# An fp32 instead of a bf16 row of column numbers in the one-hot compare of the message stage

## The chip, the core and the metric

The kernel runs on one core of one Trainium2 chip. The metric is the device time of one execution in microseconds, the median over several executions. The core has five engines that run their own instruction streams and meet through semaphores: TensorE (PE; its weight loads are shown as PEld), VectorE (DVE), ScalarE (ACT), GpSimd (POOL) and SyncE (SP).

## The reference

A graph network of two layers on 12,500 nodes with 96 features and 412,500 edges, which are sorted by target node. Cut to what matters:

```python
h = relu(layernorm(x))                               # (12500, 96)
# layer 0: a message per edge, batch-normalised over the edges, summed by target
edge_feat = mlp(edge_attr, W_edge, ...)              # (412500, 96)
message = mlp(concat([h[src], h[dst], edge_feat]), W_msg, ...)
x = x + segment_sum(message, dst) + mlp(h, W_node, ...)
# layer 1: graph convolution with the same edges
h = relu(layernorm(x))
t = (h @ W_gcn); features = segment_sum(t[src] * norm, dst)
x = x + relu(features @ W1 + b1) @ W2 + b2
```

`mlp` is a product, a relu, and a normalisation by mean and variance over all rows. The sums of layer 1 run over the same edges as those of layer 0.

## The kernel before, in words

**Stages.** The kernel first normalises the nodes and makes tables of h times two parts of W_msg (`a_tab`, `b_tab`) in DRAM, then the statistics of the edge features (to about 800 us of the profiled execution), then the messages of layer 0 (about 830 to 4300 us), then the node update and the sums of layer 1. The change lies in the message stage.

**The message stage** has 806 steps of 512 edges (four tiles of 128). In each step GpSimd issues four indirect gathers, which fetch the rows of `a_tab` at the 4 x 128 source nodes into one of four places of `gbuf` (line 1006); every sixth step has its rows from an earlier stage in a table of their own, which SyncE loads (line 1015), so GpSimd issues nothing for it. SyncE also loads edge attributes, targets and the rows of `b_tab`. TensorE multiplies the attributes (line 1060, the edge product) and forms the rest of the message input (line 1093); VectorE adds the gathered rows to it (line 1106); ScalarE applies the relu (line 1113); TensorE sums the messages by target with a one-hot (line 1125), and VectorE adds the window to the node sums (lines 1138, 1139). Every engine runs its own list of these, with the steps staggered (`msgs.run` and `msgs.earlier`): in its round i VectorE adds the gathered rows of step i-2 and then goes on to the compares for round i+1.

**What holds a gather back.** Before its first gather of step n GpSimd waits for the addition of step n-4, and for the sum of step n-6; before its second for the edge product of step n-1; before its third for the message product of step n-3 (function `gather`). These waits are constants known beforehand.

**Work for layer 1 inside the message stage.** Beside the messages the stage counts, for 100 groups of 21 edge tiles, which source nodes go to which target slots: matrices that layer 1 later multiplies with its node table. The number of a source node is split into its upper bits, which together with the target slot make a key (0 to 587), and its lower 7 bits (0 to 127); both lie as fp32 numbers, one per partition, in `keys` and `lows` (function `early_keys`). For each of the 2100 tiles VectorE makes two one-hots (function `early_onehots`): line 1176 compares a row of 588 column numbers in fp16, `iota_ke`, with the key and writes 588 bf16 columns; line 1177 compares a row of 128 column numbers with the lower bits and writes 128 bf16 columns to `low_e`. TensorE multiplies the two (line 1188, `early_counts`), ScalarE writes the counts as fp8 (line 1201), and once per group, every eight steps, ScalarE issues the store of a matrix of 1568 KB to `adj_tab`. A step has two or three such tiles, 21 in eight steps. Four buffers of each one-hot are in use; VectorE waits for the product four tiles back.

**Tables of column numbers.** GpSimd writes `iota_p`, 0 to 127 in fp32 in each partition, in the first stage. At the start of the message stage VectorE converts the row of 588 numbers to fp16 (line 1460) and `iota_p` to bf16 as `iota_le` (line 1462). `iota_p` is in use in this stage also for the one-hot of the targets (line 1081). In layer 1 there is a like compare with a bf16 row of its own (line 2036), and one of `iota_p` in fp32 with a scalar per partition, `grel` (line 2109, `group_parts`).

Of the kernel before, what the change touches and what calls it, by code (L numbers as in the profile page):

```python
# [14 lines left out]
BF16 = mybir.dt.bfloat16  # L15
# [3 lines left out]
ALU = mybir.AluOpType  # L19
# [8 lines left out]
P = 128  # L28
# [85 lines left out]
def gnn_kernel(nc, d, a, out):  # L114
# [4 lines left out]
    with ctx:  # L119
        ctx.enter_context(nc.allow_non_contiguous_dma(reason="short rows of node tables and parameters"))  # L120

        def sb(name, shape, dt=FP32):
            return ctx.enter_context(nc.sbuf_tensor(name, shape, dt))
# [3 lines left out]
        def sem(name):  # L127
            stage_sems.append(nc.alloc_semaphore(name))
            return stage_sems[-1]
# [38 lines left out]
        iota_p = sb("iota_p", [P, P])  # L168
# [52 lines left out]
        x_flat = x_all[:, :, :].rearrange("p t c -> p (t c)")  # L221
# [89 lines left out]
        with nc.Block() as block:  # L311
            @block.sync
            def _(sp):
                for q in range(GQ):
                    sp.dma_start(x_all[:, quarter(q), :], a["x"][:, quarter(q), :]).then_inc(l_x[q], 16)
                sp.dma_start(wab[:, 0:C], a["W_msg"][0:C, :]).then_inc(l_wab, 16)
                sp.dma_start(we_f, a["W_edge"]).then_inc(l_we, 16)
                sp.dma_start(src_i[:, :], a["src"]).then_inc(l_src, 16)
                sp.dma_start(dst_i, a["dst"]).then_inc(l_dst, 16)
                sp.dma_start(wab[:, C:2 * C], a["W_msg"][C:2 * C, :]).then_inc(l_par, 16)  # L320
                sp.dma_start(wnode[:, :], a["W_node"]).then_inc(l_par, 16)
                sp.dma_start(w3[:, :], a["W_msg"][2 * C:3 * C, :]).then_inc(l_par, 16)
                sp.dma_start(bm_row[:, :], a["b_msg"]).then_inc(l_par, 16)
                for j, name in enumerate(("b_node", "g_node", "beta_node", "b_edge", "g_edge", "beta_edge", "g_msg", "beta_msg")):
                    sp.dma_start(par[:, j:j + 1], a[name].rearrange("a c -> c a")).then_inc(l_par, 16)
                for c in range(NCH):
                    sp.wait_ge(n_a, c + 1)
                    sp.dma_start(a_rows[c], abuf[c % 4]).then_inc(o_a[c % 4], 16)
                for b in range(4):
                    sp.wait_ge(o_a[b], 16 * len(range(b, NCH, 4)))  # L330
                sp.wait_ge(c_pool, 14)
                sp.dma_start(a_tab[N:N + 1, :], negrow[:, :]).then_inc(o_pad, 16)
                sp.wait_ge(l_src, 16)
                sp.wait_ge(l_dst, 16)
                sp.wait_ge(l_par, 16 * 12)
                sp.wait_ge(o_pad, 16)
# [596 lines left out]
        HB = KW // 2  # L933
# [3 lines left out]
        X5 = X3 + KW  # L937
# [5 lines left out]
        low_e = wide_rows[:, :, :, :].rearrange("p b t c -> p (b t c)").bitcast(BF16).rearrange("p (b f) -> p b f", b=4)  # L943

        def key_e(n):
            return key_homes[n % 4 // 2].bitcast(BF16)[:, n % 2 * KW:(n % 2 + 1) * KW]

        iota_ke = x_flat[:, X5:X5 + HB].bitcast(F16)
        iota_le = x_flat[:, X5 + HB:X5 + HB + P // 2].bitcast(BF16)
        keys = rstd[:, 0:2 * GT].rearrange("p (b j) -> p b j", b=2)  # L950
        lows = mean[:, 0:2 * GT].rearrange("p (b j) -> p b j", b=2)
        hi_e = sdeg[:, 0:GT].bitcast(I32)
# [8 lines left out]
        n_oh = sem("early_oh")  # L961
# [107 lines left out]
        def onehot_T(dve, i, k):  # L1069
            if msgs.absent(i, k):  # L1070
                return
            dve.wait_ge(d_land[k % 2], (i * (MT // 2) + k // 2 + 1) * 16)
            dve.wait_ge(m_mm.sem, m_mm.at(MT * i + k - 2))
            dve.tensor_scalar(lhs[C:P, k % 2, :], dstbc[C:P, k % 2, :], winid[C:P, bass.ds(MT * i + k, 1)],  # L1074
                              None, ALU.is_equal).then_inc(ohT_ok.sem, 1)
# [53 lines left out]
        def add_window(dve, i, k):  # L1129
            if msgs.absent(i, k):  # L1130
                return
            base = dve.value_load(base_i[:, bass.ds(MT * i + k, 1)], min_val=0, max_val=N - 1)
            dve.wait_ge(s_mm.sem, s_mm.at(MT * i + k))
            dve.wait_ge(s_add.sem, s_add.at(MT * i + k - 1))
            if MT * i + k == 0:
                dve.wait_ge(m0, 2)
            cols = sT[0:C + 1, bass.ds(base, W)]
            dve.tensor_tensor(cols, cols, ps_s(k)[:, 0:W], ALU.add)
            dve.tensor_tensor(msum, msum, ps_s(k)[0:C, W:W + C], ALU.add).then_inc(s_add.sem, 1)  # L1139


        def early_tile(k, place):

            e, m = k // EARLY, k % EARLY
            j = GT * m // EARLY + place
            if not 0 <= e < NE or j >= GT * (m + 1) // EARLY:
                return None
            return e, j, e * GT + j

        def early_keys(dve, k):  # L1150

            if k >= SV or k % EARLY or k // EARLY >= NE:
                return
            e = k // EARLY
            src, at = src_e[:, d.early[e], :], e * 4
            steps = 0

            def link(ins):
                nonlocal steps
                steps += 1  # L1160
                ins.then_inc(n_v, 1)
                dve.wait_ge(n_v, at + steps)

            link(dve.tensor_scalar(hi_e, src, 7, None, ALU.logical_shift_right))
            link(dve.scalar_tensor_tensor(keys[:, e % 2, :], hi_e, float(SLOT), rel_e[:, e, :], ALU.mult, ALU.add))
            link(dve.tensor_scalar(two_e, src, P - 1, None, ALU.bitwise_and))
            link(dve.tensor_copy(lows[:, e % 2, :], two_e))

        def early_onehots(dve, k, second):
            tile = early_tile(k, second)  # L1170
            if tile is None:
                return
            e, j, n = tile
            if n >= 4:
                dve.wait_ge(n_mm, n - 3)
            dve.tensor_scalar(key_e(n), iota_ke, keys[:, e % 2, j:j + 1], None, ALU.is_equal)  # L1176
            dve.tensor_scalar(low_e[:, n % 4, :], iota_le, lows[:, e % 2, j:j + 1], None, ALU.is_equal).then_inc(n_oh, 1)  # L1177

        def early_counts(pe, k, second):
            tile = early_tile(k, second)  # L1180
# [209 lines left out]
        with nc.If(windowed):  # L1390
            with nc.Block() as block:
# [61 lines left out]
                @block.vector  # L1453
                def _(dve):
                    for x in (ohT_ok, w_ok, m_pre, s_add):
                        x.start(dve)
                    dve.memset(acc[:, :, :], 0.0).then_inc(acc0, 1)
                    dve.wait_ge(acc0, 1)
                    dve.wait_ge(n_iota, 1)
                    dve.tensor_copy(iota_ke, iota_e).then_inc(n_rel, 1)  # L1460
                    dve.wait_ge(n_rel, 1)
                    dve.tensor_copy(iota_le, iota_p[:, :])
                    dve.wait_ge(n_first, 1)
                    for b in range(STREAMS):
                        gs = d.early[b * NEB:(b + 1) * NEB]
                        ins = dve.tensor_tensor(rel_e[:, b * NEB:b * NEB + len(gs), :], dst_e[:, gs[0]:gs[-1] + 1, :],
                                                bank[8 - STREAMS + b][:, 0:len(gs) * GT].rearrange("p (n j) -> p n j", j=GT), ALU.subtract)
                    ins.then_inc(n_rel, 1)
                    dve.wait_ge(n_rel, 2)
                    early_keys(dve, 0)  # L1470
                    for place in range(PER_STEP):
                        early_onehots(dve, 0, place)
                    def step(i, k):
                        add_window(dve, *msgs.earlier(i, k, 5))
                        add_gathered(dve, *msgs.earlier(i, k, 2))
                        onehot_T(dve, i, k)
                        window_rows(dve, i, k)
                        early_keys(dve, MT * i + k + 1)
                        early_onehots(dve, MT * i + k + 1, 0)
                        early_peak(dve, MT * i + k - 2)  # L1480
                        early_onehots(dve, MT * i + k + 1, 1)
                        onehot(dve, *msgs.earlier(i, k, 2))
                        for place in range(2, PER_STEP):
                            early_onehots(dve, MT * i + k + 1, place)
                    msgs.run(dve, step, 5)
                    dve.wait_ge(s_add.sem, s_add.at(SV - 1))
                    dve.tensor_tensor(msum, msum, ident[0:C, 0:C], ALU.mult).then_inc(q_acc, 1)
# [892 lines left out]
```

## Time and profile before

| | |
|---|---|
| time, median of 3 runs | 5400.26 us (5397.35 to 5403.83) |
| profiled execution, its own time | 5406.46 us |
| its span, from the first to the last instruction | 5404.4 us |
| mean granted TensorE clock | 0.815 |
| busy: PE, PEld | 4482.3 us (83%), 3244.0 us (60%) |
| busy: DVE, ACT, POOL | 3672.8 us (68%), 3334.1 us (62%), 3855.4 us (71%) |

The busy time of an engine is the time that its instructions cover. Idle time is given with what ended it: an instruction of another engine, or "issue" where nothing that the profile shows was waited for. Landings of the indirect gathers are not shown as releasers. A granted clock of 1.0 is 2.4 GHz and 0.5 is 1.2 GHz.

### The profile page before, as it was taken

How to read it: one execution, taken by the hardware profiler on the slowest of the kernel's cores; microseconds unless marked ns; L12 is line 12 of the kernel's file. 1: busy time of each engine (PE TensorE's matmuls, PEld its weight loads, DVE VectorE, ACT ScalarE, POOL GpSimd, SP SyncE). 2: the span in 40 equal slices, each digit the busy share in tenths (PEclk: the TensorE clock that was granted, in tenths of full speed). 3: DMA queues.
4: the chain of work that ended last, by engine and by line, in shares of the span. 5: the costliest groups of instructions: out<-in, count | busy, mean ns of one | idle time of the engine just before them, and what ended most of it. 6: DMA issues, size and time to landing. Idle time of an engine off the chain costs nothing. (4 is left out here: it accounts for less than half of the span.)

```text
span 5404.4 us, 121177 instructions
## 1 busy us (share of the span) xinstructions
PE 4482.3 (83%) x34828; PEld 3244.0 (60%) x34828; DVE 3672.8 (68%) x12821; ACT 3334.1 (62%) x7086; POOL 3855.4 (71%) x3988
## 2 busy tenths in 40 slices
PE   6787847888888888888888888888888798999998
PEld 5421115666666666666665665666666676888888
DVE  3699966777777776777777777777777664444444
ACT  3587855766666666666676676666666543444442
POOL 2777775777777777777777777777777645777772
PEclk7555557888888888888889888888888757999997
DMA  4754543444444444444444444444444414666664
GB/s 141 223 137 133 137 108 92 122 122 121 112 119 122 121 121 120 121 122 121 121 122 123 122 121 118 113 122 120 122 122 122 131 38 129 216 210 213 209 214 174
DMA packets 374047, 729.27 MB, mean 135 GB/s; under 512 B 155476, under 2 KB 228132, under 8 KB 360340
## 3 DMA queue, kind: packets, MB, share of 16 engines
q1 hardware_dynamic: 216732, 362.57, 20.5%
q0 software_dynamic: 123184, 169.03, 14.7%
q10 hardware_dynamic: 33480, 189.91, 9.7%
q8 instruction: 296, 4.85, 0.4%
q14 instruction: 355, 2.91, 0.2%
HBM read 502.83 MB, written 218.24 MB: 133 GB/s over the span
## 5 line engine op out<-in xcount | busy, mean ns | idle before, releaser
L1006 POOL DMA_INDIRECT gbuf<-a_tab,src_i x2672 | 2615.2, 979 | 847.4 <-issue 734.1
L1201 ACT ACTIVATE x_all<-psum 128x588 fp8e4<-128x588 f32 x2100 | 1454.5, 695 | 838.5 <-PE psum L1188 818.5
L1125 PE MATMUL psum<-mo 128*97 128x128 f32 x6448 | 1026.7, 308 | 7.2 <-DVE acc L1139 7.2
L1106 DVE TENSOR_TENSOR pre<-psum,gbuf 128x384 f32<-128x384 f32 x806 | 449.3, 557 | 843.1 <-issue 469.3
L1093 PE MATMUL psum<-rhs,lhs 128*128 128x96 f32 x6448 | 971.0, 301 | 0.0
L1125 PEld LDWEIGHTS psum<-mo 128*97 128x97 f32 x6448 | 836.7, 183 | 217.8 <-issue 210.5
L1093 PEld LDWEIGHTS psum<-rhs,lhs 128*128 128x128 f32 x6448 | 921.4, 219 | 63.7 <-issue 7.9
L1991 POOL DMA_INDIRECT sq<-t_tab,src_i x620 | 611.7, 987 | 188.9 <-issue 141.1
L1188 PE MATMUL psum<-sq,wide_rows 128*128 128x294 bf16 x2100 | 484.9, 318 | 313.9 <-DVE wide_rows L1177 306.2
L1188 PE MATMUL psum<-x_all,wide_rows 128*128 128x294 bf16 x2100 | 486.9, 319 | 298.3 <-DVE wide_rows L1177 292.1
L647 POOL DMA_INDIRECT gbuf<-a_tab,src_i x536 | 511.7, 955 | 226.0 <-issue 161.4
L1113 ACT ACTIVATE mo<-pre 128x384 f32<-128x384 f32 x806 | 418.8, 520 | 269.6 <-DVE pre L1106 224.5
L1177 DVE TENSOR_SCALAR wide_rows<-x_all,mean 128x128 bf16<-128x128 bf16 x2100 | 550.3, 262 | 0.0
L1067 ACT ACTIVATE lhs<-psum,par 96x512 f32<-96x512 f32 x806 | 544.5, 676 | 3.2 <-PE psum L1060 3.1
L763 PE MATMUL psum<-x_all,w 36*96 36x512 bf16 x806 | 413.6, 639 | 101.6 <-ACT x_all L789 85.4
L789 ACT ACTIVATE x_all<-psum,par 96x1024 f32<-96x1024 f32 x403 | 438.1, 1109 | 92.8 <-DVE sT L814 44.2
L814 DVE BATCH_NORM_STATS2 sT<-x_all 96x6 f32<-96x512 f32 x806 | 480.3, 670 | 8.6 <-issue 8.0
L1188 PEld LDWEIGHTS psum<-sq,wide_rows 128*128 128x128 bf16 x2100 | 199.9, 111 | 424.0 <-DVE wide_rows L1177 411.0
L1188 PEld LDWEIGHTS psum<-x_all,wide_rows 128*128 128x128 bf16 x2100 | 199.4, 111 | 409.3 <-DVE wide_rows L1177 385.3
L1074 DVE TENSOR_SCALAR lhs<-x_all,winid 32x512 f32<-32x512 int32 x806 | 408.0, 506 | 26.3
L1176 DVE TENSOR_SCALAR sq<-x_all,rstd 128x588 bf16<-128x588 f16 x1050 | 401.1, 382 | 13.0
L1176 DVE TENSOR_SCALAR x_all<-x_all,rstd 128x588 bf16<-128x588 f16 x1050 | 400.2, 381 | 13.0
(259 smaller groups left out, 5982.1 us busy)
## 6 DMA issues: line engine op xcount, KB each, us to landing
adj_tab<-x_all ACTq DMA_DIRECT2D x100, 1568.0 KB
gbuf<-a_tab,src_i POOLq DMA_INDIRECT x3224
x_all<-dst_row SPq DMA_DIRECT2D x806, 64.0 KB
nf<-adj_tab SPq DMA_DIRECT2D x50, 896.0 KB
x_all<-adj_tab SPq DMA_DIRECT2D x50, 800.0 KB
gbuf<-adj_tab SPq DMA_DIRECT2D x50, 768.0 KB
x_all<-attr_parts SPq DMA_DIRECT2D x403, 72.0 KB
x_all<-attr_parts ACTq DMA_DIRECT2D x795, 36.0 KB
```

The costliest lines, as they stand in the source:

```text
L647: g.indirect_dma_start(gbuf[:, n % NX, t, :], None, a_tab[:, :], bass.IndirectOffsetOnAxis(ap=src_i[:, first + t:first + t + 1], axis=0)). ...
L814: dve.bn_stats(estat[:, i * EG + k, :], er[:, (k // 2) % 3, (k % 2) * ES:(k % 2) * ES + cols]).then_inc(e_stat.sem, 1)
L1006: g.indirect_dma_start(gbuf[:, k % 4, t, :], None, a_tab[:, :], bass.IndirectOffsetOnAxis(ap=src_i[:, first + t:first + t + 1], axis=0)).t ...
L1067: act.activation(lhs[0:C, k % 2, :], ps_r(k), ACT.Relu, bias=par[:, B_EDGE:B_EDGE + 1]).then_inc(r_ok.sem, 1)
L1093: ins = pe.matmul(ps_m(k)[:, t, :], lhs[:, k % 2, t * TILE:(t + 1) * TILE], rhs[:, k % 2, :], start=True, stop=True)
L1106: dve.tensor_tensor(pre[:, k % 2, :, :], ps_m(k), gbuf[:, k % 4, :, :], ALU.add).then_inc(m_pre.sem, 1)
L1125: ins = pe.matmul(ps_s(k), mo[:, k % MB, t, W:W + C + 1], mo[:, k % MB, t, 0:W + C], start=(t == 0), stop=(t == SUP - 1))
L1176: dve.tensor_scalar(key_e(n), iota_ke, keys[:, e % 2, j:j + 1], None, ALU.is_equal)
L1177: dve.tensor_scalar(low_e[:, n % 4, :], iota_le, lows[:, e % 2, j:j + 1], None, ALU.is_equal).then_inc(n_oh, 1)
L1188: ins = pe.matmul(ps_e(n)[:, b, :], low_e[:, n % 4, :], key_e(n)[:, b * HB:(b + 1) * HB], start=True, stop=True)
L1201: act.activation(stage[:, e % 2, :, j * SLOT:(j + 1) * SLOT].rearrange("p (b h) s -> p b h s", b=2), ps_e(n).rearrange("p b (h s) -> p b h ...
L1991: g.indirect_dma_start(g_rows[:, b % TR, t, :], None, t_tab[:, :], bass.IndirectOffsetOnAxis(ap=src_i[:, first + t:first + t + 1], axis=0) ...
```

## The change

The bf16 row `iota_le` goes, with the conversion that made it. The compare of the lower bits reads the fp32 row `iota_p` in its place. Its scalar per partition (`lows`, fp32) and its output (`low_e`, bf16) stay, and so do all semaphores and the order of all other instructions. VectorE's list is one instruction shorter.

```diff
--- before.py
+++ after.py
@@ -946,7 +946,6 @@
             return key_homes[n % 4 // 2].bitcast(BF16)[:, n % 2 * KW:(n % 2 + 1) * KW]
 
         iota_ke = x_flat[:, X5:X5 + HB].bitcast(F16)
-        iota_le = x_flat[:, X5 + HB:X5 + HB + P // 2].bitcast(BF16)
         keys = rstd[:, 0:2 * GT].rearrange("p (b j) -> p b j", b=2)
         lows = mean[:, 0:2 * GT].rearrange("p (b j) -> p b j", b=2)
         hi_e = sdeg[:, 0:GT].bitcast(I32)
@@ -1174,7 +1173,7 @@
             if n >= 4:
                 dve.wait_ge(n_mm, n - 3)
             dve.tensor_scalar(key_e(n), iota_ke, keys[:, e % 2, j:j + 1], None, ALU.is_equal)
-            dve.tensor_scalar(low_e[:, n % 4, :], iota_le, lows[:, e % 2, j:j + 1], None, ALU.is_equal).then_inc(n_oh, 1)
+            dve.tensor_scalar(low_e[:, n % 4, :], iota_p[:, :], lows[:, e % 2, j:j + 1], None, ALU.is_equal).then_inc(n_oh, 1)
 
         def early_counts(pe, k, second):
             tile = early_tile(k, second)
@@ -1459,7 +1458,6 @@
                     dve.wait_ge(n_iota, 1)
                     dve.tensor_copy(iota_ke, iota_e).then_inc(n_rel, 1)
                     dve.wait_ge(n_rel, 1)
-                    dve.tensor_copy(iota_le, iota_p[:, :])
                     dve.wait_ge(n_first, 1)
                     for b in range(STREAMS):
                         gs = d.early[b * NEB:(b + 1) * NEB]
```

## Rows read from the trace of the kernel before

**Rows 1.** The page: busy us (share of the span) and instructions of each engine.
```profile
PE 4482.3 (83%) x34828; PEld 3244.0 (60%) x34828; DVE 3672.8 (68%) x12821; ACT 3334.1 (62%) x7086; POOL 3855.4 (71%) x3988
```

**Rows 2.** Windows: length, each engine's busy time and instructions, PEclk, DMA share, GB/s.
```profile
1000.00:2000.00 1000.00, 817.21 (x5167) 610.18 (x5165) 722.22 (x2761) 683.49 (x1685) 759.82 (x777) 0.87 0.42 121
...
2000.00:3000.00 1000.00, 820.91 (x5173) 613.57 (x5174) 721.04 (x2762) 684.98 (x1687) 759.59 (x775) 0.87 0.43 122
...
2041.00:2046.00 5.00, 4.55 (x19) 3.54 (x20) 3.87 (x16) 2.08 (x5) 2.77 (x3) 0.50 0.23 49
```

**Rows 3.** Groups, 900 to 4000 us: count, busy us, mean ns, idle before, releasers.
```profile
L1006 POOL DMA_INDIRECT gbuf<-a_tab,src_i x2405 | 2354.1, 979 | 746.3 <-issue 660.6 <-DVE pre L1106 32.0 <-PE psum L1060 26.9
L1177 DVE TENSOR_SCALAR wide_rows<-x_all,mean 128x128 bf16<-128x128 bf16 x1891 | 496.1, 262 | 0.0
L1106 DVE TENSOR_TENSOR pre<-psum,gbuf 128x384 f32<-128x384 f32 x721 | 401.9, 557 | 753.5 <-issue 423.0 <-PE psum L1093 324.0
```

**Rows 4.** Waits, 900 to 4000 us: who waited for whom, total, times, longest.
```profile
POOL gbuf L1006 <- issue: 660.6, 2145, 1.8
PE psum L1188 <- DVE wide_rows L1177: 537.0, 412, 6.6
DVE pre L1106 <- issue: 423.0, 134, 7.0
DVE pre L1106 <- PE psum L1093: 324.0, 413, 2.2
POOL gbuf L1006 <- PE psum L1060: 26.9, 67, 1.8
```

**Rows 5.** Single lines, whole span: ns min/median/max, first and last start, forms.
```profile
L1006 POOL DMA_INDIRECT gbuf<-a_tab,src_i x2672: 941/947/1313, 845.9 to 4295.0; - x191
L1106 DVE TENSOR_TENSOR pre<-psum,gbuf x806: 547/558/560, 844.5 to 4298.6; 128x384 f32<-128x384 f32 x162
L1074 DVE TENSOR_SCALAR lhs<-x_all,winid x806: 485/485/734, 838.3 to 4290.0; 32x512 f32<-32x512 int32 x162
L1177 DVE TENSOR_SCALAR wide_rows<-x_all,mean x2100: 234/248/500, 837.6 to 4265.0; 128x128 bf16<-128x128 bf16 x191
L1176 DVE TENSOR_SCALAR x_all<-x_all,rstd x1050: 356/371/600, 837.3 to 4263.5; 128x588 bf16<-128x588 f16 x175
L2109 DVE TENSOR_SCALAR mo<-iota_p,grel x124: 265/277/517, 4534.2 to 5340.5; 128x128 f32<-128x128 f32 x124
L1759 DVE CAST nf<-pre x25: 226/226/227, 4349.2 to 4508.1; 128x128 bf16<-128x128 f32 x25
L1081 DVE TENSOR_TENSOR mo<-iota_p,dstrel x806: 273/282/337, 846.6 to 4299.1; 128x128 f32<-128x128 f32 x162
L1462 DVE CAST x_all<-iota_p x1: 227/227/227, 833.7 to 833.7; 128x128 bf16<-128x128 f32 x1
```

**Rows 6.** Timeline: start, length, engine, line, idle before and its releaser.
```profile
2038.66 0.95 POOL L1006 DMA_INDIRECT gbuf<-a_tab,src_i  x1 [0.30 <-issue]
...
2039.52 0.56 DVE L1106 TENSOR_TENSOR pre<-psum,gbuf 128x384 f32<-128x384 f32 x1 [6.95 <-issue]
2039.92 0.94 POOL L1006 DMA_INDIRECT gbuf<-a_tab,src_i  x1 [0.30 <-issue]
...
2041.45 0.67 PE L1188 MATMUL psum<-x_all,wide_rows 128*128 128x294 bf16 x2 [4.47 <-DVE wide_rows L1177]
...
2044.19 0.66 PE L1060 MATMUL psum<-x_all,w 36*96 36x512 bf16 x1
...
2045.12 0.95 POOL L1006 DMA_INDIRECT gbuf<-a_tab,src_i  x1 [1.76 <-PE psum L1060]
```

## The prediction

> **What bounds the kernel now.** I began with the page's busy times: GpSimd and VectorE are busy for 3855.4 and 3672.8 us, so neither looks full [rows 1]. That average is over stages, so I cut out the one that the change touches. From 1000 to 3000 us VectorE is busy 0.72 of the time and GpSimd 0.76, with the same numbers in both thousands [rows 2]: the message stage is steady. The table of groups for 900 to 4000 us then gives the reading that counts. It holds 2405 gathers of 979 ns on GpSimd (line 1006), with 746.3 us of idle time before them [rows 3]. Consecutive gathers in the timeline stand 0.30 or 0.31 us apart even when nothing holds them back [rows 6]. If that gap is the queue's own, it is 2405 x 0.305 = 733 us, and 2405 x (0.979 + 0.305) = 3088 of the 3100 us are gathers end to end. About 13 us are true waiting. The waits agree: 660.6 us stand under "issue" in 2145 pieces, which is 0.308 each, and 26.9 us in 67 pieces behind the edge product of TensorE (line 1060), some 6.5 us more than the fixed gap [rows 4]. The stage is bound by how fast GpSimd issues gathers.
>
> VectorE has room: 721 steps take 3100 us, or 4.30 us a step, of which it works 3.1. It idles before the addition of line 1106 for 753.5 us [rows 3]; 423.0 us of that ends with nothing of an engine, as when rows land late, and 324.0 us with TensorE [rows 4]. TensorE in turn waits 537.0 us for line 1177, the instruction that is changed [rows 4]. That row tempts one to put the change on the path, but TensorE and VectorE wait for each other inside a loop that GpSimd paces, so their waits cost time only where they reach GpSimd.
>
> **Part 1: the compare gets longer.** Line 1177 runs 2100 times [rows 5], and 1891/721 = 2.62 times a step [rows 3]. It reads 128 bf16 columns in 234 ns at the least and 248 at the median [rows 5]. The trace has the same operation on the same fp32 tile: line 2109 compares iota_p with a scalar per partition, 265 at the least and 277 at the median [rows 5], 31 and 29 ns more. It writes fp32 where the new one writes bf16; the bounds for that are the conversion of 128 columns from fp32 to bf16 (line 1759, 226 ns, so 22 ns less than now) and the two-source comparison of line 1081 (282 ns, 34 more) [rows 5]. I take +31, by the row that does the same thing. VectorE gains 2100 x 31 = 65 us of work, and 0.72 of the stage becomes 0.74. Its idle time of 753.5 us covers this. Without the cover it would be 65 us on the end.
>
> **Part 2: what this does to the gathers.** A gather lasts 941 ns at the least, 947 at the median, 1313 at the most [rows 5], with a mean of 979 [rows 3]: 32 ns over the median, 2672 x 32 = 85 us over the stage, paid in full since the gathers run end to end. VectorE shows the other half: line 1106, which reads PSUM, hardly varies (547 to 560 ns), while line 1074 goes from 485 to 734 and line 1177 from 234 to 500 [rows 5]. So gathers and those VectorE operations stop each other, and the long addition takes no part.
>
> To size it, let the one that comes second wait until the other lets go, and let VectorE hold for the time its columns take. From line 1177 (128 columns, 234 ns) and line 1176 (588 columns, 356 ns) [rows 5], a 16-bit column costs 122/460 = 0.265 ns: they hold for 34 and 156 ns. With the 31 ns of part 1 an fp32 column costs 0.507 ns: line 1074 with 512 columns holds for 260 ns, and the new line 1177 for 65. A request at a random moment waits on average the sum of the squares of the holds over twice the step. With a step of 4300 ns that is now (260² + 2.62 x (156² + 34²)) / 8600 = 15.6 ns; the 32 ns seen are about two requests a gather. After, 2.62 x (65² - 34²) / 8600 = 0.93 ns is added per request, 1.9 ns per gather, 5.1 us over 2672 gathers. The ends: every one of the 2100 lengthenings hits a gather in full, +65 us; or the shifted VectorE avoids them all, -85 us. Neither is near; the estimate reproduces a measured mean, so I take +5.
>
> The Trainium skill ("SBUF — State Buffer", Who interferes with whom) states that GpSimd and a VectorE instruction in a two-port mode exclude each other for the whole instruction, and that a tensor_scalar can be one. The trace agrees that they do (1313 against 941 ns); for whole instructions, with the minimum durations instead of the column times, the same working predicts 82 ns a request before, more than the 32 measured, and scaled to 32 it adds 4.9 us in place of 5.1.
>
> **Part 3: the waits of GpSimd.** They come in recoveries. At 2039.52 the addition had waited 6.95 us for rows to land; TensorE waited 4.47 us for line 1177, then worked until 2046 at the lower of its two clock levels (0.50, 1.2 GHz) [rows 2, 6], and the edge product that ended at 2044.85 released a gather that came 1.76 us late instead of 0.30 [rows 6]. Between landing and edge product lie the compares of one step, two as a rule: 31 to 62 ns more, up to 150 where the next step's wait counts. The true waiting is 6.5 us behind line 1060 and 660.6 - 2145 x 0.305 = 6.4 us under "issue" [rows 4]; if a late gather is 0.5 us late on average (the one shown is 1.46), that is some 26 of them, and 26 x 62 ns = 1.6 us. Ends: nothing, if the landings come later by as much; 67 x 150 ns = 10 us, if each of the 67 pieces behind line 1060 pays. I take +2.
>
> **Part 4: the removed copy.** One conversion of 128 columns, 227 ns (line 1462) [rows 5], goes from the start of the stage, where TensorE waits for the first one-hot; less the first longer compare it is -0.2 us. No semaphore or queue changes, and no other instruction moves.
>
> **Sum.** +5 + 2 - 0.2 = +7 us. Against the profiled execution, 5406.46 us (span 5404.4 and 2.1 us around it), that is 5413. This execution was 6.2 us over the median of the runs, 5400.26; carried to the median the forecast is 5407. Measurement tells about 0.2% (10.8 us) from no change, so I forecast no measurable change on the slow side.
>
> **Rivals.**
> A (slower): the lengthened compares hit the requests more often than at random. VectorE starts its step when a gather lands, so the two are in step in the stretches after a landing wait, and line 1177 follows line 1176 at once. For: the gathers' excess is uneven (median 947, mean 979). Against: a random phase explains the mean. If a third of the 2100 lengthenings hit in full, 700 x 31 = 22 us: 5422. It decides from one hit in six (350 x 31 = 10.8 us).
> B (slower): the loop of VectorE and TensorE sets the step. For: 537.0 us of waiting for line 1177. Against: only 13 us of true waiting on GpSimd. The whole 65 us would show: 5465.
> C (slower): longer idle stretches of TensorE keep it at the lower clock for longer, and the late gathers double from 13 us: 5415 to 5420. For: the stretch from 2041 to 2046 at 0.50. Against: the mean clock is 0.87 and the idle stretches come from landings, which do not change.
> D (faster): the shifted VectorE falls between requests. A fifth of the 85 us of stretching goes: 5400 + 7 - 17 = 5390. For: the phase is not random everywhere. Against: 65 us more of holding has to hide too.
> E: the fp32 compare costs what the bf16 one did, as the conversions from fp32 at 226 ns would allow. Then nothing moves: 5400.
>
> **How the numbers follow.** My forecast 0.46; E 0.08; A 0.20; C 0.10; B 0.04; D 0.12. Faster by over 0.2%: two thirds of D and 0.02 of the forecast's lower end, 0.10. Slower by over 0.2%: 0.08 of the forecast's upper end, 0.15 of A, 0.08 of C and B, 0.35. Within 0.2%: what is left, 0.55. The range: below it a part of D, above it B and the upper part of A, so 5391 to 5426. The forecast's own range is 5398 to 5414.
>
> **What would show it.** Line 1177 at 262 ns on average [rows 3] becomes about 293 and VectorE's busy time about 3735 us; if it stays near 262, E. The gathers' mean rises from 979 to 981, the median stays at 947; 985 and more is A, 975 and less is D. The waits of GpSimd behind line 1060 stay below 40 us; more, with a clock under 0.87, is C. If GpSimd's gathers show real gaps in every step, B, and my reading of the bound was wrong. A time under 5389 or over 5411 refutes the forecast.

## The result and the profile after

The changed kernel takes 5415.31 us, the median of 12 runs (5402.8 to 5422.28), against 5398.92 us for the kernel before on the same chips (12 runs, 5392.28 to 5403.87). The ratio is 1.0029, with a 95% interval from 1.002 to 1.0038: slower by about 16 us. It lies inside the range, 8 us above the forecast of 5407, but past the 0.2% within which I had put most of the chance, and past the 5411 over which I had called the forecast refuted. The profiled execution took 5413.54 us.

Page of the kernel after, the line that answers to [rows 1]:

```profile
PE 4453.0 (82%) x34828; PEld 3223.5 (60%) x34828; DVE 3731.9 (69%) x12820; ACT 3332.7 (62%) x7086; POOL 3864.5 (71%) x3988
```

The line numbers of this part of the kernel are one lower after the change: 1005 is the gather, 1176 the changed compare, 1105 the addition. The first two windows of the kernel after, as in [rows 2]; VectorE's busy share has become 0.74:

```profile
1000.00:2000.00 1000.00, 814.76 (x5153) 609.15 (x5153) 736.52 (x2752) 681.72 (x1680) 761.54 (x776) 0.87 0.42 120
2000.00:3000.00 1000.00, 812.59 (x5173) 606.53 (x5172) 738.34 (x2760) 685.69 (x1688) 761.17 (x775) 0.88 0.42 120
```

Its groups from 900 to 4000 us, as in [rows 3]:

```profile
L1005 POOL DMA_INDIRECT gbuf<-a_tab,src_i x2404 | 2361.2, 982 | 740.1 <-issue 652.3 <-DVE pre L1105 36.9 <-PE psum L1059 27.2
...
L1176 DVE TENSOR_SCALAR wide_rows<-iota_p,mean 128x128 bf16<-128x128 f32 x1890 | 555.7, 294 | 0.0
...
L1105 DVE TENSOR_TENSOR pre<-psum,gbuf 128x384 f32<-128x384 f32 x721 | 401.3, 557 | 714.8 <-issue 407.8 <-PE psum L1092 300.1
```

Its waits in the same stretch, as in [rows 4]:

```profile
POOL gbuf L1005 <- issue: 652.3, 2134, 1.2
PE psum L1187 <- DVE wide_rows L1176: 553.4, 429, 6.6
...
POOL gbuf L1005 <- PE psum L1059: 27.2, 71, 1.7
```

Single lines of the kernel after (ns min/median/max), against [rows 5]:

```profile
L1005 POOL DMA_INDIRECT gbuf<-a_tab,src_i x2672: 939/944/1312, 844.9 to 4299.1; - x191
...
L1176 DVE TENSOR_SCALAR wide_rows<-iota_p,mean x2100: 266/280/490, 836.6 to 4269.2; 128x128 bf16<-128x128 f32 x191
...
L1080 DVE TENSOR_TENSOR mo<-iota_p,dstrel x806: 273/282/295, 845.7 to 4303.1; 128x128 f32<-128x128 f32 x162
```

The compare is 32 ns longer. Of the 6.5 us between the two profiled spans (5404.4 and 5410.9 us), 5.1 are in the message stage: from the first gather to the start of the last it lasts 3454.2 us instead of 3449.1. GpSimd is still the bound. Its true waiting (idle time less 0.305 us per gather) is 740.1 - 733.2 = 6.9 us in this stretch, against 12.8 before, so nothing was lost there. What got longer is the gather, from 979 to 982 ns, although its median fell from 947 to 944. The median does not follow the change: it is 947 in the trace of before and in that of one experiment with the fp32 compare, and 944 in all the others; why is not shown. Three ns are 8 us over 2672 gathers, and this execution of before was indeed slow for its kernel (5406.46 against 5398.92 us). So the two traced executions lie only 7 us apart, and the stretching of the gathers is what to compare: mean less median is 31.7 ns before and 38.7 after, some 7 ns, or 18 us over 2672 gathers. Less the 6 us that GpSimd truly waits less, that is 12 us, near the 16 us and inside the interval of the ratio (11 to 21 us).

**Who stretches a gather.** In the instruction records of the traces, for gathers that are 20 ns or more over the shortest tenth, the end of one VectorE operation less the gather's start less its stretch is nearly always 122 ns, within 12 (before, 718 of 761 such gathers). So the stretch ends together with that operation, and this names the holder. How the 122 ns divide, between the operation letting go ahead of its recorded end and the gather asking behind its recorded start, the records don't tell. Summed over the stage, in us:

| kernel | time, us | gathers' mean, ns | target one-hot (1081) | target compare (1074) | key compare (1176) | changed compare (1177) | rows added (1052) |
|---|---|---|---|---|---|---|---|
| before (bf16) | 5399 | 979 | 47.2 | 25.4 | 8.5 | 0.2 | 2.7 |
| after (fp32) | 5415 | 983 | 64.2 | 23.0 | 0.7 | 11.4 | 2.6 |

(Lines by their numbers before; 2 to 3 us in each trace fit none.) The prediction had left the target one-hot out. It has two inputs in SBUF and does not itself get longer (282 ns before and after), but it follows the compares. Sorted by when it starts relative to the gather that meets it, it stands in two groups. Before, 168 gathers meet one that started 50 to 100 ns earlier and wait 63 ns; 196 meet one that started 0 to 50 ns earlier and wait 133 ns. After, 148 wait 99 ns, and 216, whose one-hot starts 25 to 50 ns after them, wait 196 ns. One group's wait grew by 36 ns, the other's by 63, which fits one and two of the compares, each 32 ns longer. The random phase of the prediction does not hold. One gather of the second group in the timeline of the kernel before (start and length in us):

```profile
1917.16 0.25 DVE L1177 TENSOR_SCALAR wide_rows<-x_all,mean 128x128 bf16<-128x128 bf16 x1
1917.32 0.28 DVE L1081 TENSOR_TENSOR mo<-iota_p,dstrel 128x128 f32<-128x128 f32 x1
1917.35 1.08 POOL L1006 DMA_INDIRECT gbuf<-a_tab,src_i  x1 [0.31 <-issue]
```

And one in the timeline of the kernel after:

```profile
1954.35 0.28 DVE L1176 TENSOR_SCALAR wide_rows<-iota_p,mean 128x128 bf16<-128x128 f32 x1
1954.51 1.14 POOL L1005 DMA_INDIRECT gbuf<-a_tab,src_i  x1 [0.30 <-issue]
1954.55 0.28 DVE L1080 TENSOR_TENSOR mo<-iota_p,dstrel 128x128 f32<-128x128 f32 x1
```

Both gathers were released in the usual 0.30 us and then took 1.08 and 1.14 us where 0.94 is normal. In the second the one-hot's recorded start comes after the gather's, and it still goes first. I read this as a handover: the compare ahead of it holds, and the one-hot takes over. The runs with memsets below test it.

### The profile page after: what moved, and what is told of

The parts are those of the page before. It is cut to its first block and busy times, and to the rows that moved or that the text cites. A ratio compares the mean times of both kernels' runs of the same rounds, so it can differ in the third digit from the quotient of the medians.

```text
span 5410.9 us, 121177 instructions
## 1 busy us (share of the span) xinstructions
PE 4453.0 (82%) x34828; PEld 3223.5 (60%) x34828; DVE 3731.9 (69%) x12820; ACT 3332.7 (62%) x7086; POOL 3864.5 (71%) x3988
## 5 line engine op out<-in xcount | busy, mean ns | idle before, releaser
L1176 DVE TENSOR_SCALAR wide_rows<-iota_p,mean 128x128 bf16<-128x128 f32 x2100 | 617.8, 294 | 0.0
L1200 ACT ACTIVATION_READ_ACCUMULATOR x_all<-psum 128x1 f32 x2100 | 407.7, 194 | 0.0
```

Source lines behind the costliest of these rows:

```text
L1176: dve.tensor_scalar(low_e[:, n % 4, :], iota_p[:, :], lows[:, e % 2, j:j + 1], None, ALU.is_equal).then_inc(n_oh, 1)
L1200: act.activation(stage[:, e % 2, :, j * SLOT:(j + 1) * SLOT].rearrange("p (b h) s -> p b h s", b=2), ps_e(n).rearrange("p b (h s) -> p b h ...
```

## The experiments

The first four tested whether the one-hot is the holder, and whether time in VectorE's list or the compare's own hold is what costs. The "moved" kernels make the one-hot of step k inside the addition of the window for step k-2, in the next round:

```diff
+            onehot(dve, *msgs.earlier(i, k, -2), iota_q)
             dve.tensor_tensor(cols, cols, ps_s(k)[:, 0:W], ALU.add)
...
-                        onehot(dve, *msgs.earlier(i, k, 2))
```

There VectorE alone uses the PSUM bank of the sums, so `iota_q`, 32 column numbers, can lie in it.

**The fp32 compare, one-hot moved, its row in PSUM** (the edit above on the kernel after, with `iota_q = bank[3][:, 480:480 + W]`).

> The changed kernel with the target one-hot (line 1081 of before, 1080 of after) made one place later in VectorE's list, inside the addition of the window, and with its row of 32 column numbers read from PSUM, so that it has one SBUF input instead of two. Theory P (phase): gathers and VectorE hold each other up, the runs of compares start where a gather lets go, and the next gather then meets the target one-hot at a fixed place behind the compares; each 31 ns ahead of it is paid in full. P expects that the gathers no longer wait for the one-hot: their mean falls from 983 ns to 970 or less, and the time from 5415 to 5385 us or less. Theory H (hold): only the longer hold of the compare itself matters, met at random moments: gathers' mean 981 to 985 ns, time 5410 to 5420. Theory W (waits): the compare delays the edge product and GpSimd's true waits grow: no change either, 5410 to 5420.

Measured: 5343.75 us, ratio to before 0.9889 (0.9874 to 0.9904). The gathers' mean is 956 ns, and no gather any longer waits for the one-hot.

```profile
L1006 POOL DMA_INDIRECT gbuf<-a_tab,src_i x2450 | 2343.0, 956 | 758.4 <-issue 671.4 <-DVE pre L1106 34.4 <-PE psum L1060 22.4
...
L1081 DVE TENSOR_TENSOR mo<-psum,dstrel 128x128 f32<-128x128 f32 x734 | 206.6, 281 | 32.3 <-PE psum L1125 25.0 <-issue 5.4
```

The one-hot is as long as before; only its second SBUF input is gone. Theories H and W fall.

**The same with the row in SBUF** (`iota_w` in place of `iota_q`).

> The control for the run before: the changed kernel with the target one-hot at the same later place in VectorE's list, its row still in SBUF. P: the move alone shifts the phase a little, gathers' mean within 8 ns of 983, 5395 to 5435 us, and the run with the row in PSUM is at least 15 us faster than this one. H and W: 5410 to 5420 us, and the two runs within 5 us of each other.

Measured: 5368.44 us, 0.9935 (0.9921 to 0.9948); mean 965 ns.

```profile
L1005 POOL DMA_INDIRECT gbuf<-a_tab,src_i x2436 | 2349.5, 965 | 751.9 <-issue 668.1 <-DVE pre L1105 30.2 <-PE psum L1059 27.7
```

The control is 25 us slower, and the one-hot again holds gathers for 22.3 us. The move alone gained more than P's ±20 us: 47 us against the kernel after.

**The bf16 compare, one-hot moved, row in PSUM** (the first edit on the kernel before).

> The kernel before (bf16 compare) with the target one-hot moved and its row in PSUM, as in the first run. P: most of the 16 us between the two compares goes when the one-hot holds nobody: the first run minus this one is under 8 us. H: the compare's own hold is untouched, so the difference stays at about 16 us. W: 16 us.

Measured: 5375.13 us, 0.995 (0.9936 to 0.9963); mean 968 ns. Every theory missed: here the fp32 compare is faster, by 31 us. A new holder stands in the trace: the key compares stretch 295 gathers by 142 ns on average, 41.6 us, against 0.5 us with the fp32 compare. So the change has no fixed price; what it costs or gains depends on the operations that stand behind it.

**The bf16 compare with a memset behind each.**

```diff
             dve.tensor_scalar(low_e[:, n % 4, :], iota_le, lows[:, e % 2, j:j + 1], None, ALU.is_equal).then_inc(n_oh, 1)
+            dve.memset(idle_e[:, n % 100:n % 100 + 1], 0.0)
```

> The kernel before with a memset of one column behind each bf16 compare: VectorE's list gets longer by some 60 to 100 ns per compare, two to three times the 31 ns of the change, but by an operation without an SBUF input. P: the end of the target one-hot moves by that much and the gathers wait longer, mean 987 to 1000 ns, 5420 to 5460 us. H: nothing is held longer, gathers' mean 977 to 981 and 5395 to 5403 us. W: gathers' mean unchanged, but the waits of GpSimd beyond the fixed gap grow from 13 to over 25 us, 5412 to 5430 us.

Measured: 5351.28 us, 0.9901 (0.9886 to 0.9916). All three missed, P in sign: 2100 more instructions made the kernel 51 us faster. The memset delays the next operation by only 9 ns (median start to start 171 instead of 162), and its end by 10 (from the start of the compare to the end of a one-hot behind it 455 instead of 445). The group of one-hots that start up to 25 ns ahead of a gather, 152 of them, stretches it no more (3 ns), and the one-hots last 330 ns instead of 284: now they wait. From this came theory S: an operation that holds nothing, between two that hold, lets the waiting gather go first.

**One memset per step, straight ahead of the one-hot.**

```diff
+                        dve.memset(idle_e[:, (MT * i + k) % 100:(MT * i + k) % 100 + 1], 0.0)
                         onehot(dve, *msgs.earlier(i, k, 2))
```

> The kernel before with one memset of one column per step, straight ahead of the target one-hot (line 1081), which so far follows a compare at once in steps with two tiles. In the run with a memset behind every compare the next operation began only 9 ns later. Theory S (shift and handover): the two SBUF inputs of the one-hot hold up the gather that asks while it runs or while it stands directly behind a holding compare; an operation between them that holds nothing lets the gather go first. S expects the later group of stretched gathers (some 200 at 133 ns) to vanish: gathers' mean 966 to 972 ns instead of 979, 5360 to 5385 us. Theory T (shift alone): every ns ahead of the one-hot is paid by some 400 gathers, 9 ns make +4 us: 5398 to 5408 us. Theory L (longer list): any additional operation that holds nothing gives its share of the gain of the padded run, 51 us over 2.62 pads a step, about 20 us: 5375 to 5385.

Measured: 5364.16 us, 0.993 (0.9916 to 0.9943); mean 963 ns, a little less than S said. Timeline of a gather that comes 0.02 us after a one-hot, as in the example before, and goes first:

```profile
1942.01 0.25 DVE L1178 TENSOR_SCALAR wide_rows<-x_all,mean 128x128 bf16<-128x128 bf16 x1
1942.18 0.35 DVE L1082 TENSOR_TENSOR mo<-iota_p,dstrel 128x128 f32<-128x128 f32 x1
1942.20 0.94 POOL L1007 DMA_INDIRECT gbuf<-a_tab,src_i  x1 [0.30 <-issue]
1942.21 0.06 DVE L1483 MEMSET x_all<- 128x1 f32 x1
```

**The same memset straight behind the one-hot** (the two lines in the other order).

> The kernel before with the same one memset per step, straight behind the target one-hot. S: nothing opens ahead of the one-hot, the groups of stretched gathers stay: mean 975 to 982 ns, 5388 to 5408 us. T: 5396 to 5406. L: the same gain as with the memset ahead, 5375 to 5385 us.

Measured: 5398.51 us, 0.9993 (0.9984 to 1.0002): no change. As many instructions as in the run before, 34 us apart by one place in the list. The one-hot holds 46.6 us of gathers, as in the kernel before. Theories T and L fall with the run ahead of the one-hot and this one together.

**The fp32 compare with a memset behind each** (the padding edit on the kernel after).

> The changed kernel (fp32 compare) with a memset of one column behind every compare. S: the later group (216 gathers at 196 ns) goes, 42 us: 5360 to 5385 us, gathers' mean 965 to 972 ns; what the fp32 compare still costs against the bf16 one with pads (5351) is the 33 to 62 ns of the earlier group, 5 to 15 us. T: 5418 to 5430. L: 5360 to 5370.

Measured: 5360.28 us, 0.9927 (0.9914 to 0.9941); mean 963 ns, a little less than S said. The 161 gathers whose one-hot starts 50 to 75 ns after them are stretched by 11 ns on average; in the kernel after, the group with its one-hot 25 to 50 ns behind waited 196. Against the padded bf16 kernel it is 9 us slower: the groups that still meet the one-hot wait 109 ns instead of 76 on average, 28.2 us against 17.0.

**The bf16 compare, one-hot moved, row in SBUF.**

> The bf16 partner of the run with the one-hot moved and its row in SBUF (5368 us with the fp32 compare). S and T: with other places of the one-hot the 33 ns per compare move other groups of gathers; from the fp32 run the earlier group (105 gathers at 96 ns) falls back by 33 ns, so 3 to 5 us less, but key compares can become holders as in the PSUM run: 5355 to 5380 us. A fixed price of the fp32 compare, whatever its neighbours (theory H, longer hold): 16 us below the fp32 run, 5352.

Measured: 5387.65 us, 0.9975 (0.9964 to 0.9985). The expectation missed by 8 us: it did not weigh the key compares that it named, which hold 40.4 us of gathers here. The fp32 partner is 19 us faster. Theory H, for which the bf16 kernel would have been the faster, falls once more.

**Both compares with the row in PSUM and the memsets.** These two test S on another holder, the key compare.

> The bf16 compare with the target one-hot moved and its row in PSUM (5375 us), and a memset of one column behind every compare. There some 295 gathers wait about 142 ns each for a key compare (line 1176 of before), which follows the lower-bits compare at once. Theory S: the memset opens the way ahead of the second key compare, so that these gathers go first: about 40 us less, 5330 to 5345 us, gathers' mean 952 to 958 ns, and the key compares are held up instead. Theory T (shift alone): 9 ns per compare move the group by 9 to 18 ns: 5370 to 5382 us.

> The fp32 compare with the target one-hot moved, its row in PSUM (5344 us), and the same memsets. S: what is left there is mostly the conversion-like compare of targets (line 1074), whose neighbours do not change, so little is left to open: 5335 to 5348 us, and the difference of the two compares within 10 us. T: 5344 to 5355 us.

Measured: bf16 5336.32 us, 0.9877 (0.986 to 0.9893); fp32 5343.87 us, 0.9887 (0.987 to 0.9903). Both inside S's numbers. T falls with the bf16 kernel; the fp32 one lies at the lower end of T's range (5344) and decides nothing. The bf16 kernel gains 39 us over its partner without memsets, and the key compares, which gathers had waited for, are now held up themselves. The group of the key compares that write x_all, 900 to 4000 us, without memsets:

```profile
L1178 DVE TENSOR_SCALAR x_all<-x_all,rstd 128x588 bf16<-128x588 f16 x956 | 367.8, 385 | 11.9
```

The same group with memsets, 16 ns longer on average:

```profile
L1179 DVE TENSOR_SCALAR x_all<-x_all,rstd 128x588 bf16<-128x588 f16 x966 | 387.6, 401 | 12.0
```

A gather that asks 0.09 us after a key compare, in the timeline without memsets:

```profile
2415.58 0.23 DVE L1179 TENSOR_SCALAR wide_rows<-x_all,mean 128x128 bf16<-128x128 bf16 x1
2415.73 0.36 DVE L1178 TENSOR_SCALAR x_all<-x_all,rstd 128x588 bf16<-128x588 f16 x1
2415.82 1.08 POOL L1007 DMA_INDIRECT gbuf<-a_tab,src_i  x1 [0.30 <-PE psum L1126]
```

And one 0.08 us after, in the timeline with memsets:

```profile
2731.51 0.43 DVE L1179 TENSOR_SCALAR x_all<-x_all,rstd 128x588 bf16<-128x588 f16 x1
2731.53 0.06 DVE L1181 MEMSET x_all<- 128x1 f32 x1
2731.59 0.94 POOL L1008 DMA_INDIRECT gbuf<-a_tab,src_i  x1 [0.30 <-issue]
```

The places overlap, so a shift by 9 ns is not the reason: of key compares that start 90 to 70 ns ahead of a gather, the 146 without a memset stretched it by 149 to 168 ns and lasted 362 to 368 ns (means of 5 ns steps of the start); the 235 with one stretched it by 2 to 5 ns and lasted 419 to 431 ns.

**All kernels together.** The time follows the gathers' mean (2672 gathers, so 1 ns is 2.7 us), and the mean follows the holders. The means 979 and 965 are from the two traces whose median is 3 ns higher. The last difference, +8, is not clear of the noise, as the two ratios' intervals overlap for the most part:

| kernel | bf16: us, mean ns, one-hot / key compare hold, us | fp32: the same | fp32 less bf16 |
|---|---|---|---|
| as it stands | 5399, 979, 47 / 8 | 5415, 983, 64 / 1 | +16 |
| memset behind each compare | 5351, 958, 17 / 0 | 5360, 963, 28 / 0 | +9 |
| one-hot moved | 5388, 972, 14 / 40 | 5368, 965, 22 / 0 | -19 |
| moved, row in PSUM | 5375, 968, 0 / 42 | 5344, 956, 0 / 0 | -31 |
| moved, in PSUM, memsets | 5336, 954, 0 / 1 | 5344, 956, 0 / 0 | +8 |

## Why the prediction was right or wrong

**The bound** was read rightly: in all twelve kernels GpSimd's gathers run end to end (true waiting 6.9 to 13.9 us of the 3100), and the wait of TensorE for the changed line, 537.0 us before and 553.4 after, stayed off the path. Rival B (+65 us) fell.

**Part 1** was right: +31 ns forecast, 262 to 294 ns measured [rows 3]; VectorE's busy time 3731.9 us, 3735 forecast.

**Part 2 failed**, in its model and in its size. The step "a request at a random moment waits on average the sum of the squares of the holds over twice the step" gave 5 us; the stretching grew by some 18 us. That this formula reproduced the 32 ns of before with "about two requests a gather" was a coincidence, and I took it for evidence. Two things were wrong in it. The holders were three compares, and the target one-hot, the largest of them with 47.2 of some 87 us, was not among them; I had its row [rows 5], with a maximum of 337 ns, and used it only for its duration. Line 1106 takes one input from PSUM, and from its steady time I passed to the compares without looking at the operations with two SBUF inputs. And the phase is not random: nearly all of the one-hot's hits stand in two groups, which moved by 36 and 63 ns in full. Rival A had the right mechanism in outline, lengthened compares that meet requests in step, and the measured 5415 lies between my 5407 and its 5422; it expected a third of the lengthenings to hit, 22 us, and the runs show the one-hot behind them as what is met. 64.2 - 47.2 = 17.0 us are the one-hot and 11.2 the compare itself; the key compares give back 7.8 and the target compares 2.4.

The Trainium skill ("SBUF — State Buffer", Who interferes with whom) states that a VectorE instruction with two SBUF inputs contends with a GpSimd instruction that reads SBUF. The gathers read their row numbers there, and the runs agree: with one of the one-hot's inputs in PSUM the 22.3 us of its holds are gone, and 25 us of the time.

**Part 3** was forecast at +2 us; the true waiting fell by 6 us in the stretch. The twelve traces have 6.9 to 13.9 us, and the fp32 kernels no more than the bf16 ones, so no cost of this kind shows; the spread between executions of one kernel was not measured. Rival C fell with it: the clock is 0.87 and 0.88 in the two windows.

**Part 4**, -0.2 us: the first gather comes 1.0 us earlier, which one pair of executions can't tell from chance.

**The sum** of +7 became +16. The likeliest case, no change that can be measured, did not come; the case of slower by over 0.2%, at 0.35, did. Of what I said to look for, the gathers' mean rose to 982, near the 981 of the forecast, but only because the median had moved against it; mean less median would have been the better sign.

**What stays open.** Why the groups stand where they do is only argued: VectorE's compares are released where the previous gather lets go (they last up to 500 ns [rows 5]), so the two lists keep in step. Where a gather asks was not measured by itself; without a memset the key compare goes first when it starts 70 ns or more ahead of the gather, and the gather goes first when it is 60 ns or less. With memsets this border lies at 90 to 95 ns, where few gathers fall. For the one-hot a memset moves it by more than 100 ns: in the kernel before all 14 one-hots that start 75 to 125 ns after a gather still go first, and with the memset ahead none of the 163 that start up to 25 ns before one does. That is more than the memset's 59 ns, so for the one-hot a mere delay can't be the reason; for the key compare, whose border moves by some 30 ns, handover and a later moment of asking are not told apart. In the moved kernels the 33 ns of the fp32 compare carry the key compare across this border (bf16: most start 86 to 95 ns ahead; fp32: 51 to 65), which is how a longer instruction gained 31 us.

## What to carry to other kernels

Where GpSimd's gathers are the bound, VectorE is not off the path because it has idle time: list which of its operations end as a stretched gather gets on, and count each one's hits, before any average. A small lengthening can then count in full for the groups that stand behind it, and here the sign turned with the neighbours, so such a change is measured together with another place or a gap for the operation that holds. What gained here was to take the holder away (another place and one input in PSUM) or to put an operation that holds nothing ahead of it: both together gave 5336 us with the bf16 compare, 1.2% below the kernel before. With the fp32 compare, the one-hot moved and its row in PSUM, the memsets added nothing (5344 us both times).

## What the runs showed that I had not expected

Two holding operations of VectorE back to back shut a waiting gather out until the second one lets go; a memset of one column between them (59 ns long, 9 ns of delay) reversed the order, at the same recorded start relative to the gather. 2100 such memsets took 51 us off the kernel, 806 ahead of the one-hot took 36, and 806 behind it nothing (ratio 0.9993). And the one-hot with two SBUF inputs, some 280 ns long, stretched gathers by some 250 to 290 ns where it started 75 to 125 ns after them.
